# Feed-forward pipeline on eight cores: the token scales spread and copied one slot later, the second product eleven slots behind

## Chip, cores and metric

The kernel runs on the eight cores of one Trainium2 chip, each with its own share of the batch and no exchange between them. The metric is the device time of the slowest core in microseconds (us). Three runs of the kernel before gave a median of 1584.92 us (1581.98 to 1586.66).

## What is computed

X is 16 sequences x 2048 tokens x 1024 features, so a core has two sequences, 4096 tokens. One post-norm transformer layer is computed:

```
q, k, v = X Wq^T + bq, X Wk^T + bk, X Wv^T + bv
scores  = q k^T / 32, masked to j <= i, softmax over the QUERY axis i (axis=-2)
x = layernorm(X + attn v)
h = bit_linear(x, w1)         # 1024 -> 4096; activations rounded to int8 per token,
                              # weights to -1/0/1 by one mean over the whole matrix
h = silu(depthwise_conv1d(h over tokens, 3 taps, one filter per hidden feature) + b)
y = bit_linear(h, w2)         # 4096 -> 1024; again int8 per token, ternary weights
out = layernorm(x + y)
act_quant(h): scale = 127 / max(max_over_hidden |h|, 1e-5), one scale per token
```

What matters here is the last line: a token of h can be rounded only when its maximum over all 4096 hidden features is known, that is, when the first product, the convolution and the silu of all 32 hidden blocks of its tokens are done.

## The kernel before

The first 590 us are the attention and the preparation of the ternary weights; the change touches nothing there. The feed-forward part is one loop over slots `n`, written out once per engine (the four `for n in range(NSLOT)` loops of L631, L1057, L1241 and L1390). Every engine runs its own list in order and waits on semaphores. The tokens of a core are 8 chunks `c` of 512 tokens; a chunk has 32 hidden blocks `s` of 128 features. For n from 0 to 255 slot n works on chunk n // 32 and block n % 32. Below, "slot 7 of a chunk" is a slot with n % 32 = 7.

In slot n:

- TensorE runs `w1_group(n)`: 8 matmuls 128x512 (L630) into one of three banks, for which it waits for `hs_done` of slot n-3, that is, until VectorE has read that bank. Then it runs `w2_step`: 8 matmuls (L667) of the second product for an earlier chunk, step k = n - 32 - LAG with LAG = 10. A chunk has 32 such steps, 8 for each of its four tiles of 128 tokens. A step waits for `gq_done` of its own data.
- VectorE runs `dequant` (L938: bank times token scale), `maxmin` of the block of slot n-2 (L966, L968: running maximum and minimum over the blocks), `right_tap` (L947), and `quantise` (L1022) for the w2 step that TensorE takes two slots later, then what falls due of the scales and of the second layer norm.
- ScalarE runs `centre_tap` and `left_scale` (L1199, L1207), `silu` of the slot before (L1219) and `to_bf16` (L1228), which turns what `quantise` wrote into bf16 in place and raises `gq_done`.
- GpSimd runs `left_add` (L1371) and small copies of the convolution's edge.

The token scales of a chunk are made in the first slots of the next one, `c = scales_at(n, r)` meaning slot r of a chunk:

```
TensorE  slot 3  max_transposes(c)   # waits A_done: max over blocks is complete
VectorE  slot 4  token_max(c)        # L984
VectorE  slot 5  token_scales(c)     # clip L992, reciprocal L997, diag L1001, osc L1008
TensorE  slot 6  spread_scales(c)    # L651: waits diag_done; 127 * diag into bank 7
ScalarE  slot 7  copy_scales(c)      # L1235: waits sbc_mm; bank 7 into F_sbc
VectorE  slot 8  quantise(c, 0)      # waits sbc_done; LAG = 10, two slots ahead of w2
TensorE  slot 10 w2_step(c, 0)
```

`spread_scales` comes last in TensorE's slot, after the slot's w1 group and w2 step, and is two f32 passes 128x512 against a matrix of 127s.

The second layer norm of a tile j follows its eight w2 steps by `tile_at(n, d)`, where n - 32 - LAG - 8 - d = 8j: residual halves (L1036) at d = 0 and 1, statistics (L1045) at d = 2 and 3, mean (L1053) at d = 4, GpSimd's three scalars (L1378 to L1386) at d = 5, ScalarE's normalisation (L1240) at d = 6 and 7. With LAG = 10 these are the slots 2, 3, 4, 5, 6, 7, 0 and 1 modulo 8. The rounded h lives in a ring of 72 rows, `F_g`; `silu` waits for the w2 step that last reads its row (L1213 on). The SyncE queue stores finished tiles when `y_done` says so and then loads the residual of tile j + 4 and the tokens of the next chunk.

Of the kernel before, what the change touches and what calls it, by code (L numbers as in the profile page):

```python
# [52 lines left out]
def build_program(T=2048, NB=2):  # L53
# [264 lines left out]
        e8, q = divmod(w - 64, 4)  # L318
        return W1q[:, e8, q * 1024:(q + 1) * 1024]

    LAG = 10
    NTILE = 4 * NC
    NSLOT = NS + HCH + LAG + 10

    def w2_step_of(n):

        k = n - HCH - LAG
        return divmod(k, HCH) if 0 <= k < NS else None

    def tile_at(n, d):  # L330

        k = n - HCH - LAG - 8 - d
        return k // 8 if k % 8 == 0 and 0 <= k // 8 < NTILE else None
# [5 lines left out]
    def scales_at(n, r):  # L339

        return n // HCH - 1 if n % HCH == r and 1 <= n // HCH <= NC else None
# [93 lines left out]
    def tensor_program(pe):  # L435
# [53 lines left out]
        def turn_maxima(k, bank):  # L489
            pe.wait_ge(m1c_done, NT * (k + 1))  # L490
            pe.matmul(out=bank[0:16, 0:128], lhsT=m1ct[:, NT * k:NT * (k + 1)],
                      rhs=iden_f[:], start=True, stop=True).then_inc(m1t_mm, 1)
# [17 lines left out]
        def xq_transposes(g, xb):  # L510
            pe.wait_ge(xqbf_done, g + 1)
            for e8 in range(ECH):
                mm = pe.transpose(out=xb[:, e8 * 128:(e8 + 1) * 128],
                                  in_=XQ[:, e8 * 128:(e8 + 1) * 128],
                                  identity=iden_bf[:])
            mm.then_inc(xq_tr, 1)
# [93 lines left out]
        def w1_group(n):  # L610
            c, s = divmod(n, HCH)
            w = 512 if c < NC - 1 else 511
            if s == 0:
                pe.wait_ge(xq_in[c % 2], 64 * (c // 2 + 1))
            if n >= 3:
                pe.wait_ge(hs_done, n - 2)
            else:
                pe.wait_ge(xqstg_done, NR - 2)
                pe.wait_ge(xres_done, (0, 2 * NR - 1, 2 * NR)[n])
            if c == 0:  # L620
                if s >= 3:
                    pe.wait_ge(h0e_done, s - 2)
                for e8 in range(ECH):
                    mm = pe.matmul(out=B[(7, 2, 3)[s % 3]][:, s:s + 1],
                                   lhsT=W1q[:, e8, s * 128:(s + 1) * 128],
                                   rhs=xq0[:, e8, 0:1],
                                   start=(e8 == 0), stop=(e8 == ECH - 1))
                mm.then_inc(h0_mm, 1)
            for e8 in range(ECH):
                mm = pe.matmul(out=B[4 + (n + 2) % 3][:, 0:w],  # L630
                               lhsT=W1q[:, e8, s * 128:(s + 1) * 128],  # L631
                               rhs=F_xq[c % 2][:, e8, 0:w],
                               start=(e8 == 0), stop=(e8 == ECH - 1))
            mm.then_inc(w1_mm, 1)

        def max_transposes(c):
            pe.wait_ge(A_done, c + 1)
            if c:
                pe.wait_ge(sbc_done, c)
            else:  # L640
                pe.wait_ge(h0e_done, HCH)
            for j in range(4):
                mm = pe.transpose(out=X7[:, j * 128:(j + 1) * 128],
                                  in_=F_A[:, j * 128:(j + 1) * 128],
                                  identity=iden_bf[:])
            mm.then_inc(A_tr, 1)

        def spread_scales(c):
            pe.wait_ge(diag_done, c + 1)
            pe.wait_ge(amax_done, c + 1)  # L650
            pe.matmul(out=B[7][:], lhsT=full127[:],  # L651
                      rhs=F_diag[:].rearrange("p j t -> p (j t)"),
                      start=True, stop=True).then_inc(sbc_mm, 1)

        def w2_step(c, k):
            t, kk = divmod(k, 8)
            j = 4 * c + t
            pe.wait_ge(gq_done, HCH * c + k + 1)
            if kk == 0:
                if j >= 2:  # L660
                    pe.wait_ge(res_done, 2 * (j - 1))
                else:
                    pe.wait_ge(xqstg_done, NR)
                    pe.wait_ge(m1t_done, 2)
            for cs in range(4 * kk, 4 * kk + 4):
                for h in range(2):
                    mm = pe.matmul(out=B[2 * (j % 2) + h][:],  # L667
                                   lhsT=F_g[:, grow(c, cs), t * 128:(t + 1) * 128],
                                   rhs=W2q[:, cs, h * 512:(h + 1) * 512],
                                   start=(cs == 0), stop=(cs == HCH - 1))  # L670
            mm.then_inc(w2_mm, 1)
# [4 lines left out]
        for n in range(NSLOT):  # L676
            if n < NS:
                w1_group(n)
            if n == 1:
                xq_transposes(NR - 2, X0)  # L680
            if n == 6:
                pe.wait_ge(xqstg_done, NR - 1)
                turn_maxima(1, B[0])
            if n == 7:
                xq_transposes(NR - 1, X1)
            step = w2_step_of(n)
            if step:
                w2_step(*step)
            c = scales_at(n, 3)
            if c is not None:  # L690
                max_transposes(c)
            c = scales_at(n, 6)
            if c is not None:
                spread_scales(c)

# [390 lines left out]
    def scalar_program(act):  # L1086
# [32 lines left out]
        def norm_row(g):  # L1119
            xs = XS[g % 2]  # L1120
            act.wait_ge(anm_done, g + 1)
            act.activation(out=xs[:], in_=xs[:], func=AF.Identity,  # L1122
                           scale=rs[g % 2][:, 0:1], bias=nm[g % 2][:, 0:1]
                           ).then_inc(ln_done, 1)
# [64 lines left out]
        def centre_tap(n):  # L1189
            s = n % HCH  # L1190
            act.wait_ge(hs_done, n + 1)
            if n < HCH:
                act.wait_ge(h0e_done, n + 1)
                act.wait_ge(hs_zero, 3)
            else:
                act.wait_ge(edge_done, n - HCH + 1)
            if n >= 3:
                act.wait_ge(g_done, n - 2)
            act.activation(out=F_y[n % 3][:], in_=F_hs[n % 3][:, 1:513],  # L1199
                           func=AF.Identity, scale=w1c[:, s:s + 1]  # L1200
                           ).then_inc(tap1_done, 1)

        def left_scale(n):
            s = n % HCH
            if n >= 2:
                act.wait_ge(tap0_done, n - 1)
            act.activation(out=F_z[n % 2][:], in_=F_hs[n % 3][:, 0:512],  # L1207
                           func=AF.Identity, scale=w0c[:, s:s + 1]
                           ).then_inc(z_done, 1)

        def silu(n):
            c, s = divmod(n, HCH)
            act.wait_ge(tap2_done, n + 1)  # L1213
            if n == 0:
                act.wait_ge(pv_mm, 2 * NR)
            if n >= NGR:
                c0, s0 = divmod(n - NGR, HCH)
                act.wait_ge(w2_mm, HCH * c0 + 24 + s0 // 4 + 1)
            act.activation(out=F_g[:, grow(c, s), :], in_=F_y[n % 3][:],  # L1219
                           func=AF.Silu, bias=cbc[:, s:s + 1], scale=1.0  # L1220
                           ).then_inc(g_done, 1)

        def to_bf16(c, k):
            t, kk = divmod(k, 8)
            q = HCH * c + k
            r = grow(c, 4 * kk)
            act.wait_ge(u8_done, q + 1)
            act.copy(out=F_g[:, r:r + 4, t * 128:(t + 1) * 128],  # L1228
                     in_=F_u8[q % 3][:]).then_inc(gq_done, 1)
# [15 lines left out]
        for n in range(NSLOT):  # L1245
            if n < NS:
                centre_tap(n)
                left_scale(n)
            if 1 <= n <= NS:
                silu(n - 1)  # L1250
            step = w2_step_of(n + 2)
            if step:
                to_bf16(*step)
            if n == 1:
                norm_row(NR - 1)
            if n == 2:
                xq_stage(NR - 2, X0)
            if n == 4:
                xq_to_bf16(NR - 1)
            if n == 7:  # L1260
                maxima_out(1, B[0])
            if n == 8:
                xq_stage(NR - 1, X1)
            c = scales_at(n, 7)
            if c is not None:
                copy_scales(c)
            for h in range(2):
                j = tile_at(n, 6 + h)
                if j is not None:
                    normalise(j, h)  # L1270
# [186 lines left out]
```

## Time and profile before

| | |
|---|---|
| median of 3 runs | 1584.92 us (1581.98 to 1586.66) |
| profiled execution, own time | 1580.81 us |
| its span, slowest core (core 2) | 1579.2 us |
| spans of the eight cores | 1565.3 to 1579.2 us |
| mean granted TensorE clock of the eight cores | 0.978 to 0.982 |
| TensorE matmul busy | 1450.9 us (92%), 7386 matmuls |
| VectorE busy | 1199.7 us (76%) |
| ScalarE busy | 999.8 us (63%) |
| GpSimd busy | 611.6 us (39%) |

The span runs from the first to the last instruction of the core; the execution's own time is 1.6 us longer. A busy share is an average over stages: it does not say in which stage an engine sets the pace. In the rows further down a timeline row reads: start in us from the span's start, duration in us, engine, line, operation, out<-in, count, and in brackets the idle time before it with what ended that. A windows row reads: stretch, its length, then busy time of TensorE's matmuls, of its weight loads, of VectorE, ScalarE and GpSimd with their instruction counts, then the granted clock of TensorE (1.00 is full speed), the DMA share and GB/s.

### The profile page before, as it was taken

The numbers are of one execution on the slowest core, as the hardware profiler recorded it, in microseconds if no ns is written. First come the engines' busy times: TensorE is split into PE (matmuls) and PEld (weight loads), VectorE is DVE, ScalarE is ACT, GpSimd is POOL, SyncE is SP. The second block draws the span as 40 slices with busy tenths as digits, with TensorE's granted clock in tenths as the row PEclk, the third lists the DMA queues.
The fourth block names the chain that finished last, engine by engine and source line by source line (L and its number), as shares of the span: only waits on it lengthen the run. The fifth ranks groups of instructions, "written<-read, shape, count | busy, mean of one in ns | idle before, by whom it ended". The sixth has DMA issues, their size and how long they took to land.

```text
span 1579.2 us, 30383 instructions; the slowest of 8 cores (1565.3 to 1579.2 us)
## 1 busy us (share of the span) xinstructions
PE 1450.9 (92%) x7386; PEld 663.7 (42%) x7386; DVE 1199.7 (76%) x2381; ACT 999.8 (63%) x1588; POOL 611.6 (39%) x1030
## 2 busy tenths in 40 slices
PE   4989999999999887769999999999999999999996
PEld 1444444444444333324444444444444444444442
DVE  1057877748887776889898888888888888888853
ACT  0135555436766656777778767777777767777742
POOL 5001111111111115665555555555555555644411
PEclk9899999999999999989999999999999999999998
DMA  9935778746666773110021021021021021010121
GB/s 173 187 115 181 230 257 258 232 148 222 221 228 214 258 212 93 59 34 1 28 61 55 28 61 54 28 61 55 28 69 47 28 74 42 28 54 28 41 81 41
DMA packets 82591, 170.35 MB, mean 108 GB/s; under 512 B 39120, under 2 KB 39408, under 8 KB 82416
## 3 DMA queue, kind: packets, MB, share of 16 engines
q1 hardware_dynamic: 67120, 128.54, 24.7%
q0 software_dynamic: 15296, 39.87, 10.6%
q8 instruction: 62, 1.02, 0.3%
q14 instruction: 113, 0.93, 0.2%
HBM read 141.11 MB, written 41.96 MB: 116 GB/s over the span
## 4 chain that ended last, share of the span: by engine, by line
PE 58%; DVE 14%; issue 11%; DMA 6%; ACT 6%; POOL 3%; DVEq 1%; SPq 0%; ACTq 0%; POOLq 0%
PE bank L667 23%; PE bank L630 20%; PE bank L446 5%; PE bank L458 4%; PE bank L482 3%; POOL F_y L1371 2%; DVE F_y L947 2%; DMA WqB<-wq 2%; ACT F_z L1207 2%; PE bank L504 2%; ACT F_g L1219 2%; DVE misc L832 2%; DMA STA<-w1t 1%; PE bank L526 1%; DVE bst L819 1%
## 5 line engine op out<-in xcount | busy, mean ns | idle before, releaser
L630 PE MATMUL bank<-F_xq,W1q 128*128 128x512 bf16 (+1 forms) x2048 | 495.2, 386 | 2.0 <-DVE F_hs L938 2.0
L667 PE MATMUL bank<-W2q,F_g 128*128 128x512 fp8e4 x2048 | 477.8, 379 | 5.2 <-ACT F_g L1228 5.2
L1371 POOL TENSOR_TENSOR F_y<-F_y,F_z 128x512 f32<-128x512 f32 (+1 forms) x256 | 348.9, 1363 | 286.7 <-ACT F_z L1207 284.6
L667 PEld LDWEIGHTS bank<-W2q,F_g 128*128 128x128 bf16 x2048 | 200.3, 98 | 248.7 <-issue 9.3
L630 PEld LDWEIGHTS bank<-F_xq,W1q 128*128 128x128 fp8e4 x2048 | 200.2, 99 | 247.4 <-issue 23.4
L1199 ACT ACTIVATE F_y<-F_hs,cols 128x512 f32<-128x512 f32 x256 | 184.7, 721 | 186.4 <-DVE F_hs L938 169.6
L938 DVE TENSOR_TENSOR F_hs<-bank,F_m 128x512 f32<-128x512 f32 (+1 forms) x256 | 175.7, 686 | 97.7 <-PE bank L630 80.6
L1219 ACT ACTIVATE F_g<-F_y,cols 128x512 bf16<-128x512 f32 x256 | 184.2, 720 | 29.5 <-DVE F_y L947 28.1
L1022 DVE TENSOR_TENSOR F_u<-F_g,F_sbc 128x512 int8<-128x512 bf16 x256 | 192.6, 756 | 1.7 <-ACT F_sbc L1235 1.7
L947 DVE SCALAR_TENSOR_TENSOR F_y<-F_hs,cols,F_y 128x512 f32<-128x512 f32 (+1 forms) x256 | 192.2, 751 | 1.5 <-POOL F_y L1371 1.5
L1228 ACT CAST F_g<-F_u 128x512 bf16<-128x512 int8 x256 | 154.7, 605 | 47.4 <-DVE F_u L1022 47.0
L1207 ACT ACTIVATE F_z<-F_hs,cols 128x512 f32<-128x512 f32 x256 | 180.9, 707 | 0.0
L1099 ACT ACTIVATE UT<-bank,cvec 128x512 bf16<-128x512 f32 x64 | 44.0, 687 | 149.5 <-PE bank L458 149.5
L458 PE MATMUL bank<-XT,GM 128*128 128x512 bf16 x512 | 121.6, 385 | 10.8 <-DVE misc L762 10.7
L482 PE MATMUL bank<-XT,UT 128*128 128x512 bf16 (+3 forms) x640 | 125.8, 352 | 5.4 <-ACT A_P L1113 2.3
L446 PE MATMUL bank<-WvT,XT 128*128 128x512 bf16 x512 | 118.9, 387 | 10.2 <-DVE misc L762 10.2
L966 DVE TENSOR_TENSOR F_Mx<-F_Mx,F_g 128x512 bf16<-128x512 bf16 x240 | 105.7, 440 | 13.4 <-ACT F_g L1219 13.3
L968 DVE TENSOR_TENSOR F_Mn<-F_Mn,F_g 128x512 bf16<-128x512 bf16 x240 | 99.8, 416 | 0.0
L1363 POOL COPY F_carry<-F_hs 128x2 f32<-128x2 f32 x224 | 60.8, 272 | 90.5 <-DVE F_hs L938 88.9
L1318 POOL DMA_DIRECT2D s_xln<-XS x32 | 20.4, 636 | 176.8 <-ACT XS L1122 176.8
L482 PEld LDWEIGHTS bank<-XT,UT 128*128 128x128 bf16 x640 | 60.3, 99 | 59.4 <-issue 9.6
L446 PEld LDWEIGHTS bank<-WvT,XT 128*128 128x128 bf16 x512 | 50.5, 99 | 73.5 <-issue 16.0
(126 smaller groups left out, 1478.2 us busy)
## 6 DMA issues: line engine op xcount, KB each, us to landing
STA<-w1t SPq DMA_DIRECT2D x64, 512.0 KB, 6.1
STA<-w2t SPq DMA_DIRECT2D x48, 512.0 KB, 6.5
XS<-x SPq DMA_DIRECT2D x32, 512.0 KB, 5.0
s_xln<-XS POOLq DMA_DIRECT2D x32, 512.0 KB, 4.3
F_xt<-s_xln SPq DMA_DIRECT2D x32, 512.0 KB, 3.3
out<-F_xt SPq DMA_DIRECT2D x32, 512.0 KB, 2.6
XT<-xt POOLq DMA_DIRECT2D x32, 256.0 KB, 16.7
s_xqT<-XQG POOLq DMA_DIRECT2D x32, 256.0 KB, 3.2
```

What stands on the lines that cost most here:

```text
L446: mm = pe.matmul(out=B[6 + h][:], lhsT=XT[:, t, e8, :], rhs=WvT[:, e8, h * 512:(h + 1) * 512], start=(e8 == 0), stop=(e8 == ECH - 1))
L458: mm = pe.matmul(out=B[6 + i % 2][:], lhsT=GM[:, e8, f * 128:(f + 1) * 128], rhs=XT[:, 4 * g:4 * g + 4, e8, :], start=(e8 == 0), stop=(e8 ...
L482: mm = pe.matmul(out=B[ci][:, 0:n * 128], lhsT=UT[g // 4 % 2][:, f, t % 4 * 128: (t % 4 + 1) * 128], rhs=XT[:, a:a + n, f, :], start=(f == ...
L630: mm = pe.matmul(out=B[4 + (n + 2) % 3][:, 0:w], lhsT=W1q[:, e8, s * 128:(s + 1) * 128], rhs=F_xq[c % 2][:, e8, 0:w], start=(e8 == 0), sto ...
L667: mm = pe.matmul(out=B[2 * (j % 2) + h][:], lhsT=F_g[:, grow(c, cs), t * 128:(t + 1) * 128], rhs=W2q[:, cs, h * 512:(h + 1) * 512], start= ...
L938: dve.tensor_tensor(out=F_hs[n % 3][:, 2:2 + w], in0=B[4 + (n + 2) % 3][:, 0:w], in1=F_m1[c % 2][:, 0:w], op=ALU.mult).then_inc(hs_done, 1)
L947: dve.scalar_tensor_tensor(out=y, in0=F_hs[n % 3][:, 2:2 + z], scalar=w2c[:, s:s + 1], in1=y, op0=ALU.mult, op1=ALU.add).then_inc(tap2_don ...
L1022: dve.tensor_tensor(out=F_u8[q % 3][:], in0=F_g[:, r:r + 4, t0:t0 + 128], in1=F_sbc[c % 2][:, t0:t0 + 128].unsqueeze(1) .to_broadcast([128 ...
L1199: act.activation(out=F_y[n % 3][:], in_=F_hs[n % 3][:, 1:513], func=AF.Identity, scale=w1c[:, s:s + 1]).then_inc(tap1_done, 1)
L1207: act.activation(out=F_z[n % 2][:], in_=F_hs[n % 3][:, 0:512], func=AF.Identity, scale=w0c[:, s:s + 1]).then_inc(z_done, 1)
L1219: act.activation(out=F_g[:, grow(c, s), :], in_=F_y[n % 3][:], func=AF.Silu, bias=cbc[:, s:s + 1], scale=1.0).then_inc(g_done, 1)
L1371: pool.tensor_tensor(out=y, in0=y, in1=F_z[n % 2][:, a:512], op=ALU.add).then_inc(tap0_done, 1)
```

## The change

Three numbers are changed. The spreading matmul goes from slot 6 to slot 7 of a chunk, the copy of its result from slot 7 to slot 8, and all w2 steps, with their `quantise`, `to_bf16` and the layer norm of their tiles, from a lag of 10 slots to 11. `NSLOT`, which counts all slots, grows by one. `max_transposes` (slot 3), `token_max` (slot 4) and `token_scales` (slot 5) stay where they are. There are no new functions.

```
-    LAG = 10
+    LAG = 11
     NTILE = 4 * NC
     NSLOT = NS + HCH + LAG + 10
@@ tensor_program
-            c = scales_at(n, 6)
+            c = scales_at(n, 7)
             if c is not None:
                 spread_scales(c)
@@ scalar_program
-            c = scales_at(n, 7)
+            c = scales_at(n, 8)
             if c is not None:
                 copy_scales(c)
```

## Rows read from the trace of the kernel before

**Rows 1.** The page: busy time of TensorE, and the chain that ended last by engine.
```profile
PE 1450.9 (92%) x7386; PEld 663.7 (42%) x7386; DVE 1199.7 (76%) x2381; ACT 999.8 (63%) x1588; POOL 611.6 (39%) x1030
...
PE 58%; DVE 14%; issue 11%; DMA 6%; ACT 6%; POOL 3%; DVEq 1%; SPq 0%; ACTq 0%; POOLq 0%
```

**Rows 2.** Windows over two feed-forward stretches of one chunk each.
```profile
722.00:820.50 98.50, 96.08 (x449) 43.46 (x446) 90.57 (x157) 72.40 (x116) 57.37 (x91) 1.00 0.13 36
936.20:1052.20 116.00, 113.50 (x520) 51.03 (x518) 99.78 (x185) 86.42 (x137) 64.20 (x109) 0.99 0.16 49
```

**Rows 3.** TensorE's waits (total, times, longest): whole execution, then 722 to 1486.
```profile
PE bank L651 <- DVE F_diag L1001: 21.4, 7, 6.3
...
PE bank L651 <- DVE F_diag L1001: 15.1, 6, 2.9
```

**Rows 4.** Timeline of TensorE, slot 6 of the second chunk boundary.
```profile
816.19 1.89 PE L667 MATMUL bank<-W2q,F_g 128*128 128x512 fp8e4 x8
820.59 1.10 PE L651 MATMUL bank<-F_diag,full 128*128 128x512 f32 x2 [2.50 <-DVE F_diag L1001]
823.25 1.89 PE L667 MATMUL bank<-W2q,F_g 128*128 128x512 fp8e4 x8
```

**Rows 5.** Timeline of TensorE, third chunk boundary, and the spread of the seventh.
```profile
934.91 1.31 PE L651 MATMUL bank<-F_diag,full 128*128 128x512 f32 x2 [2.50 <-DVE F_diag L1001]
936.01 3.41 PE L630 MATMUL bank<-F_xq,W1q 128*128 128x512 bf16 x8
...
1399.04 1.22 PE L651 MATMUL bank<-F_diag,full 128*128 128x512 f32 x2 [2.21 <-DVE F_diag L1001]
```

**Rows 6.** Windows right behind the spread of the third and of the seventh boundary.
```profile
936.20:938.00 1.80, 1.80 (x6) 0.61 (x4) 1.80 (x5) 1.80 (x3) 0.49 (x2) 0.50 0.00 0
...
1400.00:1402.00 2.00, 2.00 (x6) 0.76 (x5) 2.00 (x6) 1.68 (x3) 0.20 (x1) 0.50 0.00 0
```

**Rows 7.** Timeline of VectorE and ScalarE, slots 5 to 8 of the second chunk boundary.
```profile
817.89 1.24 DVE L992 TENSOR_SCALAR F_clip<-F_amax 128x4 f32<-128x4 f32 x1
818.09 0.60 ACT L1228 CAST F_g<-F_u 128x512 bf16<-128x512 int8 x1
...
819.64 0.69 DVE L1001 TENSOR_TENSOR F_diag<-iden_f,F_rec 128x512 f32<-128x512 f32 x1 [0.17 <-DVE F_rec L997]
...
820.38 0.69 DVE L1045 BATCH_NORM_STATS2 F_bst<-F_xt 128x6 f32<-128x512 f32 x1
...
820.99 0.67 DVE L938 TENSOR_TENSOR F_hs<-bank,F_m 128x512 f32<-128x512 f32 x1
...
822.91 0.68 DVE L1022 TENSOR_TENSOR F_u<-F_g,F_sbc 128x512 int8<-128x512 bf16 x1
...
823.72 0.60 ACT L1228 CAST F_g<-F_u 128x512 bf16<-128x512 int8 x1
...
829.66 1.75 DVE L1022 TENSOR_TENSOR F_u<-F_g,F_sbc 128x512 int8<-128x512 bf16 x1
```

**Rows 8.** Timeline of the first chunk boundary, where no w2 step runs yet.
```profile
706.42 0.68 DVE L938 TENSOR_TENSOR F_hs<-bank,F_m 128x512 f32<-128x512 f32 x1
...
706.62 2.04 PE L651 MATMUL bank<-F_diag,full 128*128 128x512 f32 x2 [6.28 <-DVE F_diag L1001]
...
708.46 8.03 PE L630 MATMUL bank<-F_xq,W1q 128*128 128x512 bf16 x32
...
711.62 0.69 DVE L938 TENSOR_TENSOR F_hs<-bank,F_m 128x512 f32<-128x512 f32 x1 [3.19 <-PE bank L630]
...
716.47 1.75 DVE L1022 TENSOR_TENSOR F_u<-F_g,F_sbc 128x512 int8<-128x512 bf16 x1
...
719.28 1.89 PE L667 MATMUL bank<-W2q,F_g 128*128 128x512 fp8e4 x8 [2.79 <-ACT F_g L1228]
```

**Rows 9.** Timeline of TensorE after the last w1 group.
```profile
1493.54 1.89 PE L667 MATMUL bank<-W2q,F_g 128*128 128x512 fp8e4 x8 [1.37 <-ACT F_g L1228]
...
1504.10 60.60 PE L667 MATMUL bank<-W2q,F_g 128*128 128x512 fp8e4 x280
```

More of the change, by code:

```diff
@@ L319, in weight_dst @@
         return W1q[:, e8, q * 1024:(q + 1) * 1024]
-    LAG = 10
+    LAG = 11
     NTILE = 4 * NC
@@ L691, in tensor_program @@
                 max_transposes(c)
-            c = scales_at(n, 6)
+            c = scales_at(n, 7)
             if c is not None:
@@ L1263, in scalar_program @@
                 xq_stage(NR - 1, X1)
-            c = scales_at(n, 7)
+            c = scales_at(n, 8)
             if c is not None:
```

## The prediction, made before the changed kernel ran

> **What bounds the kernel now.** I read the page first: TensorE is busy 92% of the span and holds 58% of the chain that ended last [rows 1]. That is an average over stages, so the next view was the windows over single chunks of the feed-forward part. There TensorE is busy 96.08 of 98.5 us and 113.50 of 116.0, and VectorE 90.57 and 99.78 [rows 2]: TensorE sets the pace, and VectorE, at 86 to 92%, follows closely. The reader should see both; the second figure is what could spoil the change. The third view was the list of TensorE's waits. Between 722 and 1486 us, from the first w2 step to the last w1 group, it has a single entry: 15.1 us in 6 waits, all of the spreading matmul for the diagonal matrix of VectorE [rows 3]. Over the whole execution the same entry is 21.4 us in 7, so the first boundary has the other 6.3. The timeline shows the place: the w2 step of slot 6 starts at 816.19, the spread only at 820.59 after 2.50 us of waiting, and the matmuls behind it in the queue, which need nothing of the spread, wait with it [rows 4].
>
> **What the stall costs besides itself.** At the third boundary the w1 group behind the spread takes 3.41 us [rows 5] where a group otherwise takes 1.89, neighbours overlapping by 0.16. The windows say why: the granted clock there is 0.50, that is 1.2 GHz, after TensorE had stood for 2.50 us, and the same stands behind the seventh boundary's spread [rows 6]. The size comes from the periods. From the spread at 820.59 to the one at 934.91 are 114.32 us, 2.50 of them stall: 111.82 of work at full clock. From 934.91 to 1399.04 are 464.13 us in four periods; their four stalls are 15.1 - 2.50 - 2.50 = 10.1, so 454.0 / 4 = 113.5 of work. The difference, 1.7 us, is the loss to the lower clock. The four periods follow the third to sixth boundaries; the seventh has the same row, and only behind the second did the clock hold. That is 5 x 1.7 = 8.4 us.
>
> **The change, part by part: the spread one slot later.** TensorE's order becomes w1 and w2 of slot 7, then the spread. Slot 6 ends at 818.1: its step starts at 816.19 and takes 1.89 [rows 4]. Slot 7 is then w1 and w2 back to back, 2 x 1.73 = 3.45 us, to 821.55. (1.73 is eight matmuls at the pitch of the 280 that run in 60.60 us [rows 9]: 8 x 60.4 / 280, the last one's tail left out.) What slot 7 needs is there: its w1 the bank read in slot 4, long past, and its w2 step the conversion of VectorE's slot 5, done at 818.09 + 0.60 = 818.7, while that step would start at 819.8. The diagonal is written at 819.64 + 0.69 = 820.33 [rows 7], 1.2 us before the spread now wants it. So this wait goes entirely, 6 times: 15.1 us. The spread itself (1.10 us, less 0.2 overlapped) is paid as before.
>
> **What is late next.** After the spread TensorE is at 822.5 and runs w1 of slot 8 (its bank was read in slot 5) to 824.2. Its w2 step needs the conversion of slot 6, which ended at 823.72 + 0.60 = 824.3 [rows 7]: about 0.1 us of wait. The next step wants its data at 827.8; VectorE's slot 7 starts where slot 6 ends, about 824.1, and its quantise ends some 2.6 us later, converted at 827.4. Behind that TensorE takes 3.45 us a slot and VectorE about 2.9 to 3.3 uncontended. The danger is the lengthening of VectorE instructions beside GpSimd's addition, as 1.75 us for 0.68 at 829.66 and 1.24 us for the small clip at 817.89 [rows 7]: each costs 1.1 us, and the margin is 0.1 to 0.6 us in slots 8 to 10. I take 0.1 us for each boundary, 0.6 in all, from the one place where the rows show a deficit; the bounds are 0 and one whole lengthening, 6 x 1.1 = 6.6.
>
> **Lag 11.** Quantise, conversion, w2 step and tile work all move one slot, as the copy does, so the copy (slot 8) still precedes the first quantise (slot 9) as it did. The layer norm's pieces fall on other slots: before, VectorE had residual, residual, statistics, statistics, mean in slots 2 to 6; now in 3 to 7. Slot 4 has token_max with a residual half for statistics, slot 5 the scales with the first statistics for the second, and slot 6 gets the second one instead of the mean: +0.6 us before VectorE's slot 7, less 0.2 for the mean. That is in the 824.1 above (822.91 + 0.60 + 0.6). Slot 2 loses a residual half, but VectorE then waits for silu, so I count no gain. GpSimd's three scalars go from slot 7 to 8, ahead of nothing that the spread needs. SyncE's stores and residual loads come one slot (3.45 us) later behind their semaphores; tokens of the next chunk are queued behind one of them and are wanted some 30 slots after their buffer is free. The ring: a row is freed by a w2 step one slot later, leaving 6 slots of the 7; ScalarE would have to run 6 slots ahead of TensorE. All of these I take at 0. Their cover is gone only if VectorE or ScalarE falls behind, which is priced above.
>
> **The extra slot.** TensorE's matmuls are the same in number. One w2 step less is in the full slots and one more behind the last w1 group; what an extra slot costs is only idle time at the two ends. At the start, VectorE sets the pace. Before: TensorE holds the spread at slot 38 till 706.62 with w1 of slot 39 behind it; that group comes at 708.46 at half clock, and VectorE, ready at 708.4, waits 3.19 us to 711.62 [rows 8]. Now w1 of slot 39 goes ahead of the spread, which still waits, and it is w1 of slot 40 that comes at 708.5. VectorE does slot 39 at once (706.42 + 1.9 = 708.4 to about 710.8) and gets slot 40's bank at about 711.7, instead of starting that slot 0.6 + 0.7 + 0.7 = 2 us behind 711.62, at 713.6. From there it needs about 2.1 us for slot 40 and 2.3 for slot 41 up to the first quantise, which now stands there (estimates: 0.6 + 0.4 + 0.4 + 0.7 us each and a short wait for silu): 716.1. The conversion ends at 717.4 (plain) or 718.5 (lengthened, as it was at 716.47). The first w2 step thus starts between 717.4 and 718.5 instead of 719.28, with one w1 group (1.73 us) more done: a gain of 719.28 + 1.73 - 718.5 = 2.5 to 3.6; I take 2.8, nearer the lengthened case which the row shows. Bounds: 0, if the slow clock or another lengthening eats it, and 4.5 (all of 6.28 less one group). At the end, steps wait for conversions as before (1.37 us at 1493.54), the spread and three steps lie between, and from 1504.10 TensorE runs 60.6 us without a wait [rows 9]: 0, bounds -1 and +1.1.
>
> **The sum.** 15.1 + 8.4 + 2.8 - 0.6 = 25.7 us. On the profiled execution 1580.81 becomes 1555.1; that execution lies 4.1 us below the median of 1584.92, which becomes **1559.2 us**, 1.6% less.
>
> The trace puts the granted clock at 1.00 over 98.5 us in which TensorE is busy all but 2.4 us [rows 2], and the eight cores' mean is 0.978 to 0.982, so density alone has not lowered it here. The Trainium skill, page "TensorE: Matmul & The Clock Gate", section "Seeing it yourself", has a rule that speaks against making all cores denser: a current limiter takes a whole die to 13/16 of the clock when three of its cores run dense matmuls, and holds it. By that rule (an estimate from the page) the 780 us of full slots would already be up to 180 us longer, which the trace does not agree with; I leave it to the last rival below.
>
> **Rivals.** (1) The stall comes back one wait further: TensorE waits for ScalarE's conversion at slots 8 to 11, because VectorE's 2.9 us of work per slot gets a lengthened instruction (1.1 us). For: VectorE is 86 to 92% busy and the margin is 0.1 to 0.6 us. Against: before, TensorE ran slots 7 to 12 without a wait, VectorE just behind. With 1.1 us in each of 6 boundaries the gain is 25.7 - 6.0 = 19.7; if the clock also falls behind such waits as it does now, 11.3: 1574 us. (2) The change does not do what it says: VectorE is the true pace, so that the diagonal too comes later by the time that TensorE no longer waits. Then gain 0 to 4: 1583 us. Against: the diagonal's chain (transposes slot 3, maximum, scales) is not touched, and VectorE waits for TensorE in other slots. (3) Slower: with the pauses gone the granted clock of the full slots falls. The place is 722 to 1500 us, some 780 us. The price is 7.8 us for each per cent of the clock, so it decides from 25.7 / 7.8 = 3.3% on; at 5% the result is 1559 + 39 = 1598 us. Against it stands the clock of 1.00 through a chunk at 97.5% busy [rows 2]; for it only that no stretch of before is longer than some 114 us without a pause.
>
> **How the numbers follow.** The forecast (gain of 20 to 31) has 0.70, rival 1 (8 to 20) 0.16, rival 2 0.07, rival 3 0.07. A measurement tells about 0.3%, 4.8 us, from no change. So faster 0.87, same 0.07, slower 0.06. The forecast's own ends are gains of 15.1 + 8.4 + 0 - 3 = 20 and 15.1 + 8.4 + 4.5 + 1.1 = 29, with 2 us for the spread of medians; with rival 1 down to 11.3 the range is 1552 to 1574.
>
> **What would show it.** Right: TensorE's waits between the first w2 step and the last w1 group no longer name the spread; the distance of two spreads is about 112 us instead of 116; the granted clock behind them is 1.00; the first boundary's wait is about 4.5 us instead of 6.3 and the first w2 step starts near 718 with 44 w1 groups done. Wrong: waits of L667 for L1228 of more than 0.5 us a boundary in slots 8 to 11 (rival 1), a diagonal that ends more than 1 us later against slot 3's transposes (rival 2), or a clock below 0.99 in the middle of a chunk (rival 3).

## The result and the profile after

The changed kernel takes 1555.21 us (median of 4 runs, 1554.78 to 1558.44) beside 1583.45 us for the kernel before: a ratio of 0.983 with a 95% interval of 0.981 to 0.984, 28.2 us less. Forecast were 25.7 us less. The profiled execution took 1558.44 us; its slowest core is now core 1 with a span of 1556.9 us. In some executions, of either kernel, the four cores of one die had a lower granted clock (0.81 to 0.96 on average) and took longer; all times and ratios here leave these out. Which core is slowest changes from run to run with the start of the feed-forward part (582 to 597 us on the eight cores before, 586 to 598 us in the changed kernel), so stages are compared below as lengths inside the feed-forward part.

The busy times of the page and the chain by engine of the changed kernel, to hold against [rows 1]:

```profile
PE 1442.9 (93%) x7386; PEld 662.1 (43%) x7386; DVE 1212.0 (78%) x2381; ACT 997.5 (64%) x1588; POOL 635.1 (41%) x1030
...
PE 65%; DVE 12%; issue 9%; DMA 6%; ACT 4%; POOL 2%; DVEq 1%; SPq 1%; ACTq 0%; POOLq 0%
```

The instruction counts are the same; TensorE's matmuls took 8 us less although none is gone, and its share of the chain rose from 58% to 65%. TensorE's waits of the changed kernel from 700 to 1465 us, against [rows 3]:

```profile
PE bank L651 <- DVE F_diag L1001: 4.8, 1, 4.8
PE bank L667 <- ACT F_g L1228: 2.7, 1, 2.7
PE bank L630 <- DVE F_hs L938: 1.2, 1, 1.2
```

All three are at the first boundary. The six waits of 15.1 us are gone, and no other took their place. Timeline of TensorE at the second and third boundary, against [rows 4, 5]:

```profile
820.35 1.89 PE L667 MATMUL bank<-W2q,F_g 128*128 128x512 fp8e4 x8
822.07 1.02 PE L651 MATMUL bank<-F_diag,full 128*128 128x512 f32 x2
822.93 1.89 PE L630 MATMUL bank<-F_xq,W1q 128*128 128x512 bf16 x8
824.66 1.89 PE L667 MATMUL bank<-W2q,F_g 128*128 128x512 fp8e4 x8
...
933.76 1.02 PE L651 MATMUL bank<-F_diag,full 128*128 128x512 f32 x2
934.62 1.89 PE L630 MATMUL bank<-F_xq,W1q 128*128 128x512 bf16 x8
```

No row has an idle time in brackets. From spread to spread are 111.7 us, where it was 114.3 and then 116.0. The w1 group behind the spread takes 1.89 us where it took 3.41, and the windows of the changed kernel give the reason, against [rows 2, 6]: full clock, and TensorE busy without a gap through the whole chunk, VectorE now 90 to 93% busy.

```profile
937.00:939.00 2.00, 2.00 (x11) 0.94 (x10) 2.00 (x5) 1.90 (x5) 2.00 (x2) 1.00 0.00 0
937.00:1050.00 113.00, 113.00 (x526) 51.38 (x525) 102.06 (x188) 87.39 (x141) 70.61 (x110) 1.00 0.17 50
1050.00:1166.00 116.00, 116.00 (x540) 52.59 (x538) 107.55 (x191) 89.89 (x144) 72.49 (x115) 1.00 0.16 49
```

VectorE and ScalarE of the changed kernel around the same spread, against [rows 7]:

```profile
819.37 0.69 DVE L1001 TENSOR_TENSOR F_diag<-iden_f,F_rec 128x512 f32<-128x512 f32 x1 [0.17 <-DVE F_rec L997]
...
823.44 0.60 ACT L1228 CAST F_g<-F_u 128x512 bf16<-128x512 int8 x1
```

The diagonal is written at 820.06, 2.0 us before the spread wants it; the conversion for the step that starts at 824.66 ends at 824.04, 0.6 us early. The prediction had 1.2 us of margin at the one and a deficit of 0.1 at the other.

**Stage lengths.** For every core I took three distances from the rows of L630 and L667: first w1 matmul to first w2 matmul (start), from there to the last w1 matmul (full slots), from there to the last w2 matmul (end). Means over the eight cores of the profiled execution, in us. A kernel with lag 11 has one w1 group (1.73) more in its start, one full slot (3.45) less, and one w2 step (1.73) more in its end; the last but one column is the full stretch brought to lag 11.

| kernel | start | full slots | end | sum | full, as of lag 11 | ratio to before (95%) |
|---|---|---|---|---|---|---|
| before | 123.5 | 768.0 | 78.2 | 969.7 | 764.6 | 1 |
| changed | 123.3 | 739.0 | 79.9 | 942.2 | 739.0 | 0.983 (0.981 to 0.984) |
| changed, again | 123.4 | 738.8 | 80.0 | 942.1 | 738.8 | 0.983 (0.979 to 0.987) |
| e1 spread alone | 120.0 | 748.3 | 78.4 | 946.7 | 744.9 | 0.987 (0.983 to 0.991) |
| e2 lag alone | 126.2 | 750.8 | 79.9 | 956.9 | 750.8 | 0.991 (0.988 to 0.993) |
| e3 filler | 123.4 | 758.4 | 78.3 | 960.1 | 755.0 | 0.994 (0.992 to 0.996) |
| e4 scales in slot 4 | 121.3 | 745.7 | 78.3 | 945.3 | 742.3 | 0.984 (0.981 to 0.987) |
| e5 lag 12 | 125.1 | 736.4 | 81.6 | 943.1 | 739.8 | none formed |
| e6 spread in slot 5 | 125.6 | 792.5 | 78.7 | 996.8 | 789.1 | 1.015 (1.013 to 1.017) |
| e7 first boundary later | 121.8 | 740.6 | 79.9 | 942.3 | 740.6 | 0.982 (0.978 to 0.986) |
| e8 tiles later | 124.3 | 753.8 | 78.1 | 956.1 | 750.3 | 0.989 (0.987 to 0.992) |
| e9 spread 7, tiles later | 119.5 | 742.5 | 78.2 | 940.2 | 739.1 | 0.980 (0.976 to 0.984) |
| e10 e9 with filler at the spread | 120.3 | 743.2 | 78.1 | 941.6 | 739.8 | 0.980 (0.976 to 0.983) |
| e11 and at the first w2 step | 120.2 | 742.5 | 78.1 | 940.9 | 739.1 | 0.980 (0.977 to 0.982) |

"Changed, again" is the changed kernel run once more on the chip of e7 and e9; a ratio of 0.981 to 0.984 was expected of it. Its stages agree with those of the first run within 0.2 us, so a step of 1 us in this table is seen well; in the ratios it is not.

### The profile page after: what moved, and what is told of

The parts are those of the page before. It is cut to its first block, busy times and chain, and to the rows that moved or that the text cites. A ratio compares the mean times of both kernels' runs of the same rounds, so it can differ in the third digit from the quotient of the medians.

```text
span 1556.9 us, 30383 instructions; the slowest of 8 cores (1541.6 to 1556.9 us)
## 1 busy us (share of the span) xinstructions
PE 1442.9 (93%) x7386; PEld 662.1 (43%) x7386; DVE 1212.0 (78%) x2381; ACT 997.5 (64%) x1588; POOL 635.1 (41%) x1030
## 3 DMA queue, kind: packets, MB, share of 16 engines
q0 software_dynamic: 15296, 39.87, 10.5%
## 4 chain that ended last, share of the span: by engine, by line
PE 65%; DVE 12%; issue 9%; DMA 6%; ACT 4%; POOL 2%; DVEq 1%; SPq 1%; ACTq 0%; POOLq 0%
PE bank L667 27%; PE bank L630 23%; PE bank L446 4%; PE bank L458 4%; PE bank L482 2%; DMA STA<-w1t 2%; DMA WqB<-wq 2%; PE bank L504 2%; DVE misc L832 2%; DVE F_y L947 1%; ACT F_g L1219 1%; PE bank L526 1%; DVE bst L819 1%; ACT A_P L1113 1%; DVE XS L813 1%
## 5 line engine op out<-in xcount | busy, mean ns | idle before, releaser
L630 PE MATMUL bank<-F_xq,W1q 128*128 128x512 bf16 (+1 forms) x2048 | 489.4, 383 | 3.3 <-DVE F_hs L938 3.3
L667 PE MATMUL bank<-W2q,F_g 128*128 128x512 fp8e4 x2048 | 477.6, 379 | 5.1 <-ACT F_g L1228 5.1
L667 PEld LDWEIGHTS bank<-W2q,F_g 128*128 128x128 bf16 x2048 | 199.9, 98 | 248.2 <-issue 8.7
L630 PEld LDWEIGHTS bank<-F_xq,W1q 128*128 128x128 fp8e4 x2048 | 198.5, 98 | 244.0 <-issue 17.4
L1207 ACT ACTIVATE F_z<-F_hs,cols 128x512 f32<-128x512 f32 x256 | 180.9, 707 | 0.0
L966 DVE TENSOR_TENSOR F_Mx<-F_Mx,F_g 128x512 bf16<-128x512 bf16 x240 | 118.6, 494 | 15.8 <-ACT F_g L1219 15.5
L1363 POOL COPY F_carry<-F_hs 128x2 f32<-128x2 f32 x224 | 76.5, 342 | 64.0 <-DVE F_hs L938 61.9
L1304 POOL TENSOR_SCALAR ve<-mv 128x1 f32<-128x1 f32 x32 | 8.1, 252 | 180.7 <-DVE mv L824 180.7
```

Source lines behind the costliest of these rows:

```text
L630: mm = pe.matmul(out=B[4 + (n + 2) % 3][:, 0:w], lhsT=W1q[:, e8, s * 128:(s + 1) * 128], rhs=F_xq[c % 2][:, e8, 0:w], start=(e8 == 0), sto ...
L667: mm = pe.matmul(out=B[2 * (j % 2) + h][:], lhsT=F_g[:, grow(c, cs), t * 128:(t + 1) * 128], rhs=W2q[:, cs, h * 512:(h + 1) * 512], start= ...
```

## The experiments

**e1: the spread alone in slot 7.**

```
-            c = scales_at(n, 6)      # tensor_program; lag 10, copy in slot 7 stay
+            c = scales_at(n, 7)
```

> The spread alone moved from slot 6 to slot 7; its copy stays in ScalarE's slot 7 and the lag stays 10. Theory (the gain is the spread no longer standing in front of matmuls while the diagonal is not written; lag and copy only keep the order): the six waits of 15.1 us and the lower clock behind them go as in the changed kernel, ratio to before 0.982 to 0.985, TensorE has no wait for the diagonal in the full slots. Rival A (the eleventh slot of lag gives the room): the wait moves to the first w2 steps of a chunk, since copy, quantise and conversion follow a later spread at once; ratio 0.99 or more, and TensorE waits for ScalarE's conversion in slot 10. Rival B: the first boundary's gain of some 2 us needs the extra lag; then this kernel is 0.1% behind the changed one.

1562.45 us, ratio 0.987 (0.983 to 0.991). Both sides were partly right. The waits for the diagonal are gone from the full slots, but TensorE's w2 steps now wait for ScalarE's conversion, here from 716 to 1460 us on the slowest core, and two rows of its timeline behind the spread of the second boundary:

```profile
PE bank L667 <- ACT F_g L1228: 6.3, 12, 1.0
```

```profile
821.57 1.89 PE L667 MATMUL bank<-W2q,F_g 128*128 128x512 fp8e4 x8 [0.36 <-ACT F_g L1228]
...
829.23 1.89 PE L667 MATMUL bank<-W2q,F_g 128*128 128x512 fp8e4 x8 [0.60 <-ACT F_g L1228]
```

They are the short waits of the prediction's first rival, in slots 8 and 10. Slot 10 is the place that rival A named, but the copy is not the reason: it starts at 824.35 and takes 0.57 us, and the quantise that needs it starts only at 826.53, when VectorE comes to it, and takes 1.75 us in place of 0.68. The full stretch is 5.9 us longer than in the changed kernel. So something that comes with the lag of eleven gives VectorE room. The start is 3.5 us shorter than before.

**e2: the lag alone.**

```
-    LAG = 10                         # spread in slot 6, copy in slot 7 stay
+    LAG = 11
```

> The lag alone set to 11; spread in slot 6 and copy in slot 7 as before. Theory: the spread still waits for the diagonal, 6 times 2.5 us, with the lower clock behind it; ratio 0.998 to 1.002. Rival A (the lag gives the room): most of the gain is here, ratio 0.985 to 0.99.

1569.28 us, ratio 0.991 (0.988 to 0.993). I had expected nothing: a miss, and the most useful one. TensorE's waits on the slowest core, 716 to 1473 us:

```profile
PE bank L651 <- DVE F_diag L1001: 8.9, 6, 1.5
PE bank L667 <- ACT F_g L1228: 3.5, 1, 3.5
```

The spread still waits, but 1.5 us each time, not 2.5: with lag 11 the diagonal is written a microsecond earlier against TensorE's own order. The full stretch fell by 13.8 us, 6.2 of them waiting. The other 7.6 are the clock: behind none of these shorter pauses did it fall, on any core. It fell in another place, behind the first w2 step, whose wait grew from about 2.8 to about 3.5 us, on seven of the eight cores. Timeline of core 1:

```profile
722.19 3.57 PE L667 MATMUL bank<-W2q,F_g 128*128 128x512 fp8e4 x8 [3.54 <-ACT F_g L1228]
725.56 2.85 PE L630 MATMUL bank<-F_xq,W1q 128*128 128x512 bf16 x8
```

**e3: TensorE kept busy while it waits.**

```
         def spread_scales(c):
-            pe.wait_ge(diag_done, c + 1)
             pe.wait_ge(amax_done, c + 1)
+            if 0 < c < NC - 1:
+                for _ in range(11):
+                    pe.matmul(out=B[7][:], lhsT=iden_bf[:],
+                              rhs=W2q[:, 0, 0:512], start=True, stop=True)
+            pe.wait_ge(diag_done, c + 1)
```

> The kernel before with eleven extra 128x512 matmuls (results never used) into bank 7 ahead of the spread at the six boundaries in the full slots, so that TensorE works for about 2.4 us instead of standing. The spread still waits its time. Theory (standing still lowers the granted clock, and that costs 1.7 to 2.1 us a boundary): the 15.1 us stay, now as matmuls, and the clock holds; ratio 0.992 to 0.995, that is 8 to 12 us less, and the w1 group behind the spread takes 1.9 us in place of 3.4. Rival C (the f32 matmul of the spread or something else lowers the clock, not the pause): ratio 1.000, clock still 0.50 behind the spread.

1574.30 us, ratio 0.994 (0.992 to 0.996): work that is thrown away made the kernel some 9 us faster. Timeline of TensorE at the third boundary (in this kernel L652 are the extra matmuls, L655 is the spread):

```profile
932.09 2.54 PE L652 MATMUL bank<-W2q,iden_bf 128*128 128x512 fp8e4 x11
934.65 1.10 PE L655 MATMUL bank<-F_diag,full 128*128 128x512 f32 x2
935.58 1.89 PE L630 MATMUL bank<-F_xq,W1q 128*128 128x512 bf16 x8
```

The time of the pause is still spent, and the w1 group behind it takes 1.89 us. The pause lowers the clock, not the spread's f32 passes. The full stretch is 9.6 us shorter than before and 16.0 longer than in the changed kernel: the two halves of the gain, the clock's and the pause's, taken apart.

**e4: the scales one slot earlier on VectorE.**

```
-            c = scales_at(n, 5)      # vector_program: token_scales; all else as before
+            c = scales_at(n, 4)
```

> The kernel before, but VectorE makes the scales in slot 4 right behind the maximum, in place of slot 5; spread, copy and lag as before. Theory (only the distance between diagonal and spread matters): the diagonal is written about 3 us earlier, near 817.5 on the trace of before where TensorE wants it at 818.1, so the waits fall from 2.5 to 0 to 0.5 us and the clock holds; ratio 0.982 to 0.988. Rival D (VectorE is the true pace): the work of VectorE is the same and merely reordered, its dequant of slot 5 comes later and TensorE waits for that or for a conversion instead; ratio above 0.995.

1559.38 us, ratio 0.984 (0.981 to 0.987). Nearly the same gain, by bringing the diagonal forward instead of putting the spread back: the ratios cannot tell the two apart, while the full stretch is 3.3 us longer than in the changed kernel, with 1.1 to 1.9 us of waits for the conversion left on each core; the rest of the 3.3 us stays open. What takes the six waits away is the distance between diagonal and spread, not the slot.

**e8: only the tiles' layer-norm work one slot later.** This asks what it is in the lag that helped in e2. `tile_at` places all of that work: the residual, statistics and mean of VectorE, the scalars of GpSimd and the normalisation of ScalarE.

```
-        k = n - HCH - LAG - 8 - d    # tile_at; lag 10, spread 6, copy 7 stay
+        k = n - HCH - LAG - 9 - d
```

> The kernel before with only the layer-norm work of each tile (residual, statistics, mean, scalars, normalisation) one slot later; the w2 steps keep lag 10, the spread slot 6, the copy slot 7. It asks why a lag of 11 alone took 0.9%. Theory (VectorE's slot 2 loses a residual half, its slot 3 starts earlier, GpSimd's addition falls elsewhere and the quantise of slot 3 is no longer lengthened from 0.7 to 1.75 us, so the diagonal is written 1 us earlier): all of it is here; the six waits fall from 2.5 to about 1.5 us each, the clock loss with them, ratio 0.989 to 0.993. Rival (the later quantise and w2 steps of the lag do it): ratio 0.998 to 1.002 and waits of 2.5 us.

1569.18 us, ratio 0.989 (0.987 to 0.992): all that the lag alone gave. The place is visible in slot 3 of the second boundary. First the kernel before, timeline of its core 2 from the transposes of slot 3 (L643) on, then e8, also core 2:

```profile
807.33 0.39 PE L643 MATMUL bank<-iden_bf,F_A 128*128 128x128 bf16 x4
807.42 0.72 ACT L1199 ACTIVATE F_y<-F_hs,cols 128x512 f32<-128x512 f32 x1
808.04 0.71 ACT L1207 ACTIVATE F_z<-F_hs,cols 128x512 f32<-128x512 f32 x1
...
808.89 1.61 POOL L1371 TENSOR_TENSOR F_y<-F_y,F_z 128x512 f32<-128x512 f32 x1
809.30 1.75 DVE L1022 TENSOR_TENSOR F_u<-F_g,F_sbc 128x512 int8<-128x512 bf16 x1
```

```profile
803.30 0.39 PE L643 MATMUL bank<-iden_bf,F_A 128*128 128x128 bf16 x4
803.41 0.81 ACT L1240 ACTIVATE F_xt<-F_xt,F_nm,F_rs 128x512 f32<-128x512 f32 x1
...
804.13 0.70 ACT L1199 ACTIVATE F_y<-F_hs,cols 128x512 f32<-128x512 f32 x1
...
804.75 0.70 ACT L1207 ACTIVATE F_z<-F_hs,cols 128x512 f32<-128x512 f32 x1
...
805.29 0.68 DVE L1022 TENSOR_TENSOR F_u<-F_g,F_sbc 128x512 int8<-128x512 bf16 x1
805.59 1.50 POOL L1371 TENSOR_TENSOR F_y<-F_y,F_z 128x512 f32<-128x512 f32 x1 [0.84 <-ACT F_z L1207]
805.89 0.74 DVE L1036 SCALAR_TENSOR_TENSOR F_xt<-bank,F_osc,F_xt 128x512 f32<-128x512 f32 x1
```

Before, a quantise met GpSimd's addition and took 1.75 us. In e8 it takes 0.68 us, but not because VectorE comes to it sooner, as the theory had it: against the transposes it starts at +1.99 us, and before at +1.97. VectorE's slot 2 has no residual half there, and VectorE then waits 0.78 us for silu, so nothing is won by it. What moved is the addition, from +1.56 to +2.29 us. It waits for ScalarE's left scale (L1207), and in e8 a normalisation half (L1240, 0.81 us), which stood in slot 1 before, stands ahead of that. So the quantise has begun 0.30 us before the addition, where the addition had begun 0.41 us before the quantise, and the diagonal is written 1.0 us earlier. The rows are the same at the other boundaries on cores 0, 2 and 5 of both kernels, apart from a few tenths at the last, and so they are in e2 and in the changed kernel. That it is the normalisation, of the pieces that e8 moves together, is read from these rows; no run moved it alone. The residual beside the addition, whose one input comes from a PSUM bank, keeps its 0.74 us. The Trainium skill, page "GPSIMD Engine Reference", section "Key points", says that GpSimd shares its memory interfaces with VectorE and disturbs VectorE instructions with two SBUF inputs; the quantise has two, and these rows agree. The mean of all 256 quantises did not fall (756 ns before, 755 in the changed kernel on their slowest cores): lengthened instructions were not fewer, they stood elsewhere.

**e9: spread in slot 7 and tiles later, but lag 10.**

```
-            c = scales_at(n, 6)      # spread
+            c = scales_at(n, 7)
-        k = n - HCH - LAG - 8 - d    # tile_at
+        k = n - HCH - LAG - 9 - d
```

> Spread in slot 7 and the tiles' layer-norm work one slot later, but the w2 steps with lag 10 and the copy in slot 7. The spread alone left about 9 us of short waits of the w2 steps for ScalarE's conversion. Theory (those waits are VectorE being late by the lengthened quantise and the residual in slot 2; the lag matters only through the tile work): the full stretch is as short as in the changed kernel, ratio 0.981 to 0.985. Rival (the lag itself, one slot between copy and first w2 step, gives the room): about as the spread alone, ratio 0.986 to 0.989, with the waits for the conversion still there.

1553.91 us, ratio 0.980 (0.976 to 0.984). The full stretch, brought to one lag, is the changed kernel's (739.1 and 739.0 us), and no wait for a conversion is left in it but 0.26 us at its second step. So the lag of the second product does nothing for the full slots; the tile work that comes with it does. The sum is 2.0 us less than in the changed kernel, on account of the start. This is the fastest version of the study by stage lengths; the two medians, 1553.9 and 1557.5 us on one chip, belong to ratios with overlapping intervals.

**e6: the spread one slot earlier.**

```
-            c = scales_at(n, 6)
+            c = scales_at(n, 5)
```

> The kernel before with the spread one slot EARLIER (slot 5), copy in slot 7 and lag 10 as before. Theory (TensorE stands until the diagonal is written, so the wait is the distance between the two): six waits of 2.5 + 3.45, about 6 us each, 21 us more, and as much or more lost to the clock; ratio 1.013 to 1.020. Rival (TensorE's pause is mostly made up later, since VectorE is the true pace): ratio 1.000 to 1.006.

1609.62 us, ratio 1.015 (1.013 to 1.017), as expected. Timeline of its slot 5, and its waits from 719 to 1512 us:

```profile
822.30 2.05 PE L651 MATMUL bank<-F_diag,full 128*128 128x512 f32 x2 [5.98 <-DVE F_diag L1001]
```

```profile
PE bank L651 <- DVE F_diag L1001: 35.9, 6, 6.3
```

Each slot that the spread stands too early is paid in full, 3.45 us a boundary, and nothing of it is made up later.

**e5: one slot further.** Lag 12, spread in slot 8, copy in slot 9.

```
-    LAG = 11
+    LAG = 12
-  scales_at(n, 7) -> spread_scales;  scales_at(n, 8) -> copy_scales
+  scales_at(n, 8) -> spread_scales;  scales_at(n, 9) -> copy_scales
```

> The changed kernel moved on by one more slot: spread in slot 8, copy in slot 9, lag 12. Theory (no wait is left in the full slots, so there is nothing more to win there, and one more slot costs only what the start shows): ratio to before 0.981 to 0.984, as the changed kernel, waits for the diagonal none after the first boundary. Rival (the changed kernel still sits on an edge, VectorE just in time): some 2 to 5 us better. Rival (each slot of lag costs a slot of w1 work alone, 2.5 us): 0.984 to 0.986.

Two executions can be used, 1556.24 us (the profiled one) and 1554.87, too few for a ratio. By stage lengths the sum is 943.1 against 942.2 us: nothing more to win, and the changed kernel does not sit on an edge. The extra slot costs 0.9 us, not the 2.5 of the second rival.

**e7: the first boundary later still.** In the changed kernel, for the first chunk alone, transposes in slot 4 and spread in slot 8.

```
+            c = scales_at(n, 7) if n >= 2 * HCH else scales_at(n, 8)   # spread
+            c = scales_at(n, 3) if n >= 2 * HCH else scales_at(n, 4)   # transposes
```

> The changed kernel, but at the first boundary alone (no w2 steps yet) the transposes run in slot 4 in place of 3 and the spread in slot 8 in place of 7, so that two w1 groups instead of one are ahead of the spread and VectorE has work while TensorE stands. Theory (at the first boundary VectorE sets the pace and still waits about 1 us for a bank behind the spread): the first w2 step comes 1 to 2 us earlier, all else equal; 0.1% better than the changed kernel. Rival (that wait is not on the path): no change in the distance from the first w1 group to the first w2 step.

The first w2 step comes 1.6 us earlier, as I expected, and the full stretch is 1.6 us longer, which I had not: sum 942.3, no gain. Timeline of TensorE at the first w2 step, and a window over the stretch behind it:

```profile
716.30 3.57 PE L667 MATMUL bank<-W2q,F_g 128*128 128x512 fp8e4 x8 [4.00 <-ACT F_g L1228]
719.67 2.99 PE L630 MATMUL bank<-F_xq,W1q 128*128 128x512 bf16 x8
```

```profile
716.40:719.60 3.20, 3.20 (x8) 1.04 (x8) 3.20 (x5) 1.88 (x4) 2.47 (x4) 0.50 0.00 0
```

TensorE reached the step sooner, waited 4.00 us there in place of the 1.7 to 2.8 of the changed kernel's eight cores, and met 1.2 GHz behind it, here and on six of the other cores: the first full slots give back what the start had won.

**e10 and e11: e9 with extra matmuls at the first boundary.** Eighteen ahead of the first spread (`if c == 0`), and in e11 ten more ahead of the first w2 step.

> The kernel with spread in slot 7, tiles one slot later and lag 10, and at the first boundary, where TensorE still stands 4.8 us before the spread, eighteen extra 128x512 matmuls (results never used) there, so that the w1 groups behind the spread run at 2.4 GHz. Theory (at the start VectorE sets the pace and in that kernel no longer waits for a bank behind the spread): those groups take 1.9 us in place of up to 3.4, but the distance from the first w1 group to the first w2 step stays at 119.5 us within 0.5; ratio 0.978 to 0.983. Rival (the half-clock groups are on the path): 1 to 2 us shorter.

> As the one before, with ten more such matmuls ahead of the very first w2 step, where TensorE otherwise waits 1 to 3 us for the conversion. Theory (the wait is set by VectorE): nothing but a busier TensorE; distance from first w1 group to first w2 step 119.5 to 120.5 us, or up to 1 us longer where the extra matmuls outlast the wait; ratio 0.978 to 0.984. Rival (the low clock behind this wait costs something in the first full slots): up to 1.5 us shorter from the first w2 step to the last w1 group than 742.5 us.

1557.35 and 1555.74 us, both with a ratio of 0.980, and starts of 120.3 and 120.2 us beside 119.5 in e9: no shorter, so the rival fell, but in e10 0.8 us longer where I had expected 0.5 at most, and why is open. Timeline of TensorE in e10:

```profile
704.17 4.04 PE L652 MATMUL bank<-W2q,iden_bf 128*128 128x512 fp8e4 x18 [0.51 <-DVE F_amax L988]
708.27 1.10 PE L655 MATMUL bank<-F_diag,full 128*128 128x512 f32 x2
709.42 5.13 PE L630 MATMUL bank<-F_xq,W1q 128*128 128x512 bf16 x23
...
717.25 1.89 PE L671 MATMUL bank<-W2q,F_g 128*128 128x512 fp8e4 x8 [2.71 <-ACT F_g L1232]
```

The three w1 groups run at full clock and then TensorE waits 2.71 us for the conversion, 0.84 us in e9 on the same core. In the start VectorE sets the pace, and a faster TensorE only waits longer. The full stretch is 742.5 us in e11 and in e9, so e11's rival gains nothing over e9; in e10 it is 743.2, with the low clock behind the first w2 step on four cores, and e11's ten extra matmuls took that away.

## Why the prediction held, and which steps did not

**The wait of the spread (15.1 us).** Held: 15.1 us to nothing, on every core. e6 (one slot too early costs 3.45 us a boundary) and e4 (moving the diagonal does the same) show that it is this distance.

**The clock (8.4 us).** The mechanism held, and e3 shows it apart from the pause. Brought to one lag the full stretch fell by 764.6 - 739.0 = 25.6 us, 10.5 more than the pauses. Most of that is the clock. The distance of two spreads, less the pause in it, is 113.5 us where the clock fell and 111.8 where it held, 1.7 us as forecast. I had read the number of falls from the slowest core, which has five; over the eight cores the clock fell behind 44 of the 48 pauses, so 5.5 x 1.7 = 9.3 us. It should have been counted on all eight. The other 1.2 us had no term in the forecast. In the changed kernel the distance of two spreads is 111.6 to 111.8 us, on average some 0.15 less than in the kernel before where the clock held, which over six boundaries is 0.9; the rest lies in the first full slots, where the clock fell on two cores before and on none now.

**What is late next (0.6 us against the gain).** Forecast was a wait of 0.1 us in slot 8, and there was none. The step that failed is the list of the layer norm's pieces under "Lag 11". It moves those of VectorE and the scalars of GpSimd, and leaves out ScalarE's normalisation halves, which go from slots 0 and 1 (modulo 8) to 1 and 2. By the rows of e8 that is what takes the lengthening off the quantise of slot 3, and VectorE is 1.0 us earlier; I had it lengthened in both kernels without saying so. The sentence that slot 2 loses a residual half, "but VectorE then waits for silu, so I count no gain", is borne out. In the changed kernel, where the spread does not wait any more, this is seen only as margin, 2.0 us in place of 1.2. But it is needed: in e1, without it, the first rival came true with some 6 us, and in e9, with it and without the lag, it did not. By itself the lag is worth 0.9%, by itself the spread 1.3%, together 1.7%: the two overlap.

**The start (2.8 us).** Measured 123.5 + 1.7 - 123.3 = 1.9 us. The spread's wait of 4.79 us on core 1 is near the 4.5 forecast. From this spread to the first w2 step, forecast at 10.8 to 11.9 us, four cores took 11.3 or 11.4, and the other four 12.9 to 13.4. The timeline of core 1, against [rows 8]:

```profile
710.00 2.04 PE L651 MATMUL bank<-F_diag,full 128*128 128x512 f32 x2 [4.79 <-DVE F_diag L1001]
711.84 8.94 PE L630 MATMUL bank<-F_xq,W1q 128*128 128x512 bf16 x32
723.43 1.89 PE L667 MATMUL bank<-W2q,F_g 128*128 128x512 fp8e4 x8 [2.66 <-ACT F_g L1228]
```

The parts were not seen apart in the forecast: the spread alone takes 3.5 us off the start (e1), and the slot of lag, with the spread moved, gives 1.6 us of it back (123.3 - 1.7 - 120.0). What splits the cores stands in VectorE's rows, first of core 1, then the last one of core 2, whose spread starts at 696.12:

```profile
715.77 0.69 DVE L938 TENSOR_TENSOR F_hs<-bank,F_m 128x512 f32<-128x512 f32 x1 [1.05 <-PE bank L630]
...
720.62 1.75 DVE L1022 TENSOR_TENSOR F_u<-F_g,F_sbc 128x512 int8<-128x512 bf16 x1
```

```profile
705.80 0.68 DVE L1022 TENSOR_TENSOR F_u<-F_g,F_sbc 128x512 int8<-128x512 bf16 x1
```

On core 1 VectorE waits 1.05 us for the bank of a w1 group at the low clock; its first quantise starts 10.6 us behind the spread and is lengthened. On core 2 it does not wait for a bank, and the quantise starts at 9.7 us and is not lengthened. In the two traces of the changed kernel all nine cores that took more than 12.8 us have a bank wait of 0.5 us or more and a quantise of 1.75 us, and the other seven have neither. The forecast had the quantise start 9.5 us behind the spread (716.1 - 706.62), without a bank wait.

**The end (0).** Held: 79.9 us with one step (1.73) more, 78.2 before, against [rows 9].

**The sum.** 15.1 for the pauses, 9.3 for the clock, 1.2 without a term and 1.9 for the start are 27.5 us, which is the difference of the stage sums, 969.7 - 942.2. Forecast was 15.1 + 8.4 + 2.8 - 0.6 = 25.7; the errors have both signs. The remaining 0.7 us to the 28.2 of the medians lies before the feed-forward part or in the scatter.

**The rivals.** The first is real at lag 10 (e1) and absent in the change. The second, that VectorE sets the pace of the full slots, fell: TensorE is busy 113.00 of 113.0 us. The third, a lower clock from denser work, did not happen: 1.00 through whole chunks, and 0.984 to 0.992 on average over the eight cores, above the kernel before. The limiter that the Trainium skill describes (page "TensorE: Matmul & The Clock Gate", section "Seeing it yourself") is not seen in the executions compared here, with all eight cores on such matmuls; for them the measurement decides.

## What to carry to other kernels

An instruction that waits at the head of an in-order queue costs all independent work behind it: put it behind as much ready work as its wait lasts, and check what its producer's distance is in the trace, not in the schedule's slots. A pause of TensorE has a second price, the lower clock behind it, to be read from the windows behind the pause on every core. Before delaying a whole pipeline to make room, look which of the moved parts makes the room: here it was the layer-norm work of the tiles, by the rows one normalisation half on ScalarE, and moving that work with the spread gives the same full stretch without the longer lag.

## What the runs showed of the hardware

Behind a pause of TensorE the granted clock either fell to 1.2 GHz or held at 2.4; there was no price in between. The distance of two spreads, less the pause in it, is 111.8 us where it held and 113.5 us where it fell. Counted over the eight cores, in the full stretch:

| kernel | pause ahead of the spread, us | clock fell |
|---|---|---|
| e2, e8 | 1.2 to 1.5 | 0 of 88 |
| e8 | 1.9 | 5 of 8 |
| before | 2.2 to 2.9 | 44 of 48 |
| e6 | 5.7 to 6.3 | 48 of 48 |
| e3, filled by matmuls | under 0.5 | 0 of 48 |

In e6 the distance is 1.6 to 3.2 us longer than in the changed kernel, not 1.7: the w1 groups behind the spread and the spread itself run at the low clock. In e8 on core 2 both outcomes are seen:

```profile
815.58 1.10 PE L651 MATMUL bank<-F_diag,full 128*128 128x512 f32 x2 [1.53 <-DVE F_diag L1001]
816.51 1.89 PE L630 MATMUL bank<-F_xq,W1q 128*128 128x512 bf16 x8
...
1269.33 1.61 PE L651 MATMUL bank<-F_diag,full 128*128 128x512 f32 x2 [1.89 <-DVE F_diag L1001]
1270.74 3.10 PE L630 MATMUL bank<-F_xq,W1q 128*128 128x512 bf16 x8
```

These are counts from one kernel's schedules, not a limit for others. I had not expected that a pause of 1.9 us could matter, nor that 11 useless matmuls a chunk would pay for themselves.

GpSimd's addition and VectorE's quantise meet in two ways. Where the addition had begun first, the quantise took 1.75 us in place of 0.68. Where the quantise had begun 0.30 us before it, the quantise kept its 0.68 us.
